# Second convolution of a two-block model: sums of products on TensorE, the step factor a group ahead, logits in place

**Profiler page.** How to read it: one execution, slowest core, us unless ns; L and a number is a source line. 1 busy time by engine, 2 the same in 40 slices (tenths; PEclk the granted TensorE clock), 3 DMA queues, 4 the chain that set the end, 5 groups by cost and what they waited for, 6 DMA issues and landing times.

```text
span 1353.5 us, 23988 instructions
## 1 busy us (share of the span) xinstructions
PE 1046.1 (77%) x6235; PEld 800.7 (59%) x6297; DVE 1013.8 (75%) x1723; ACT 917.4 (68%) x1752; POOL 746.6 (55%) x835
## 2 busy tenths in 40 slices
PE   5999999987998898888866516677668677876634
PEld 4888888876777777777754314444445444544412
DVE  3766666763777777677654566999999999999993
ACT  4666666642788888788876665777776777777640
POOL 4333333322465545555440347887888788788701
PEclk9999999986999989899976656766766767667657
DMA  3222222222344334343338012222222222227400
GB/s 78 49 59 61 62 62 62 62 48 62 71 101 91 89 84 91 80 93 78 72 78 126 5 29 46 47 50 59 54 47 54 62 47 48 62 53 126 78 16 8
DMA packets 331059, 86.28 MB, mean 64 GB/s; under 512 B 325978, under 2 KB 330632, under 8 KB 331016
## 3 DMA queue, kind: packets, MB, share of 16 engines
q1 hardware_dynamic: 329784, 85.13, 29.3%
q0 software_dynamic: 512, 0.53, 0.2%
q10 hardware_dynamic: 720, 0.12, 0.0%
HBM read 60.30 MB, written 25.43 MB: 63 GB/s over the span
## 4 chain that ended last, share of the span: by engine, by line
PE 46%; ACT 18%; DVE 15%; issue 11%; POOL 6%; DMA 2%; ACTq 1%; DVEq 0%; POOLq 0%; SPq 0%
PE bank L749 9%; PE bank L728 8%; PE bank L919 7%; DVE bank L1581 4%; PE bank L695 3%; ACT L1106 3%; ACT L1105 3%; PE bank L738 3%; DVE zone L1584 3%; PE bank L659 3%; PE bank L714 3%; PE bank L705 2%; PE bank L914 2%; DVE bank L1584 2%; ACT logits L1002 1%
## 5 line engine op out<-in xcount | busy, mean ns | idle before, releaser
L524 POOL TENSOR_TENSOR zone<-zone 128x512 f32<-128x512 f32 x128 | 136.3, 1065 | 187.4 <-ACT zone L977 180.7
L534 POOL TENSOR_TENSOR zone<-zone 128x512 f32<-128x512 f32 x64 | 81.2, 1269 | 187.6 <-DVE zone L1409 187.6
L517 POOL TENSOR_TENSOR zone<-zone 128x512 f32<-128x512 f32 x128 | 140.5, 1097 | 78.6 <-DVE zone L1374 69.5
L919 PE MATMUL bank<-Wgblk,zone 128*128 128x128 f32 x768 | 178.5, 405 | 0.0
L919 PEld LDWEIGHTS bank<-Wgblk,zone 128*128 128x128 f32 x768 | 154.0, 298 | 37.1 <-issue 37.1
L728 PE MATMUL bank<-zone 64*128 64x128 f32 x1024 | 150.3, 288 | 12.1 <-issue 6.9
L728 PEld LDWEIGHTS bank<-zone 64*128 64x128 f32 x1024 | 125.6, 190 | 37.6 <-issue 37.6
L749 PE MATMUL bank<-zone 128*128 128x64 f32 x1024 | 131.6, 285 | 10.3 <-ACT zone L1030 10.3
L749 PEld LDWEIGHTS bank<-zone 128*128 128x128 f32 x1024 | 129.2, 205 | 11.4 <-ACT zone L1030 11.3
L1386 DVE TENSOR_REDUCE zone<-zone 128x8 f32<-128x512 f32 x128 | 86.9, 679 | 51.4 <-ACT zone L967 51.2
L967 ACT ACTIVATE zone<-zone 128x512 f32<-128x512 f32 x128 | 80.2, 627 | 61.0 <-POOL zone L517 60.9
(11 more groups left out here) (215 smaller groups left out, 2597.1 us busy)
## 6 DMA issues: line engine op xcount, KB each, us to landing
zone<-in_x SPq DMA_DIRECT2D x192, 128.0 KB, 2.4
zone<-x_d SPq DMA_DIRECT2D x128, 128.0 KB, 2.4
head_d<-zone SPq DMA_DIRECT2D x64, 128.0 KB, 2.0
zone<-head_d SPq DMA_DIRECT2D x64, 128.0 KB, 2.5
x_d<-zone SPq DMA_DIRECT2D x64, 128.0 KB, 2.1
out<-zone SPq DMA_DIRECT2D x64, 128.0 KB, 2.1
zone<-in_L_ffn_weight SPq DMA_DIRECT2D x8, 512.0 KB, 10.3
A<-in_L_ffn_weight SPq DMA_DIRECT2D x4, 512.0 KB, 6.6
```

Source lines behind the costliest of these rows:

```text
L517: nc.gpsimd.tensor_tensor(flat(r.dst[m]), flat(r.src[m]), across(r.stats[m][:, 1, :]), ALU.subtract)\
L524: nc.gpsimd.tensor_tensor(flat(r.dst[m]), flat(r.dst[m]), across(r.stats[m][:, 4, :]), ALU.mult)\
L919: mm = nc.tensor.matmul(o[:, c], xT[m][:, c], Wgblk[:, w, :], start=False, stop=i == G - 1)
```

**Timings so far.**

- median of 3 runs: 1355.89 us (1355.3 to 1363.5)
- the profiled execution: 1355.33 us, span 1353.5 us, mean granted TensorE clock 0.824
- busy over the span: PE 1046.1, DVE 1013.8, ACT 917.4, POOL 746.6 us
- the stretch 900 to 1200 us, all second convolution, per 100 us: PE 73 to 75, DVE 94, ACT 73 to 74, POOL 82 us; granted clock 0.69 to 0.70
- last operation of a group (L1655, new rows): 32 times, the first starts at 839.3 us, the last at 1294.7 us
- L695, one 128x512 f32 product as two instructions, 300 to 500 us: 36 instructions, 21.1 us busy

**Computes.**

```python
forget_gate = sigmoid(x_ri @ Wf + bf + 2.0)
input_gate = sigmoid(x_ri @ Wi + bi)
delta = softplus(x_ri @ Wd + bd) * 0.1
...
Bx_r = Br * x_r - Bi_ * x_i
Bx_i = Br * x_i + Bi_ * x_r
inp_r = delta[..., :c] * input_gate[..., :c] * Bx_r
inp_i = delta[..., c:] * input_gate[..., c:] * Bx_i
def step(h_state, _):
    h_r, h_i = h_state
    Ah_r = Ar * h_r - Ai * h_i
    Ah_i = Ar * h_i + Ai * h_r
    return ((fg_r * Ah_r + inp_r, fg_i * Ah_i + inp_i), None)
(h_r, h_i), _ = scan(step, (0, 0), None, length=16)
...
logits = einsum('bsd,ed->bse', layernorm(t), gate_w) + gate_b
probs = softmax(logits, axis=1)
vals, idx = top_k(probs.transpose(0, 2, 1), 8)
```

**Modification.**

- `complex_sum` on TensorE adds the four GpSimd products of a complex product into `big` in PSUM, by matmuls with the identity and the negated identity: once for the input (`bx`, out of `n_`) and once for the own term (`mu`, out of `m_`). GpSimd's two sums and VectorE's two go.
- t - d is made by two more matmuls into `beta`; ScalarE takes its logarithm at the end of the step before, behind the squares of t and d. VectorE's subtraction goes, and its product t * V2 waits for the logarithm. V2 moves to PSUM.
- delta times input gate (`m0`) is computed by VectorE one group ahead, in SBUF; the product of gate and beta (`gf`) goes to SBUF.
- GpSimd computes the next group's products with B before this group's products with A.
- VectorE writes the logits of the second expert layer straight into place, and ScalarE's copy goes; the bias is added to the eight top values.
- On TensorE the third gate's matmuls come behind the own term's sum.

```diff
@@ -185,15 +186,16 @@

         taken[0] = rows_end
         gl = [carve(3, K, C) for _ in range(2)]
-        bx = [carve(K, C) for _ in range(2)]
-        mu, ua = carve(K, C), carve(K, C)
+        bx = carve(K, C)
+        gf, ua, m0 = carve(K, C), carve(K, C), carve(K, C)
         m_, n_ = ([carve(K, CH) for _ in range(4)] for _ in range(2))
         tr, de = ([carve(K, CH) for _ in range(2)] for _ in range(2))
-        d2, d4, d8, V2, V4, V8, inv, y_, a0 = (carve(K, CH) for _ in range(9))
+        d2, d4, d8, V4, V8, inv, y_, a0 = (carve(K, CH) for _ in range(8))
+        V2 = bank[:, 6, K * C // 2:].rearrange("p (k c) -> p k c", k=K)
         big = psR.rearrange("p (k c) -> p k c", k=K)
         quad = psQ.rearrange("p (k c) -> p k c", k=K)
         pw, beta = (psCo[:, i * K * CH:(i + 1) * K * CH].rearrange("p (k c) -> p k c", k=K) for i in range(2))
-        rstd_e, scaled = carve(G * P // 2), carve(G * P // 2)
+        rstd_e = carve(G * P // 2)
         tsqT = tsq.rearrange("p k c -> p (k c)")

...
@@ -584,32 +586,29 @@
             def conv1(st):
                 if st.on(2):
                     scale(st, 2, 2, INPUT)
-                if st.on():
-                    pool.wait_ge(s["vector_did"], v_did(st, "u"))
-                    pool.nop(nofuse=True)
-                    u = by_image(bx[st.slot()])
-                    for i, (p, h) in enumerate(((Are, re), (Aim, im), (Are, im), (Aim, re))):
-                        nc.gpsimd.tensor_tensor(by_image(m_[i]), plane(p, st), u[:, :, :, h], ALU.mult)\
-                            .then_inc(s["own_did"], 1)
                 if st.on(1):
                     m = st.slot(1)
                     xr = by_image(flat(xn[m]))
                     pool.wait_ge(s["plane_sb"], CHUNKS * 2)
                     pool.wait_ge(s["xn"], 2 * NG + st.group(1) + 1)
                     if st.on(0):
-                        pool.wait_ge(s["ahead_did"], ahead_did(st, "bx_i"))
-                    if st.on(-1):
-                        pool.wait_ge(s["vector_did"], v_did(st, "ua", -1))
+                        pool.wait_ge(s["bx_ps"], st.group() + 1)
                     for i, (p, h) in enumerate(((Bre, re), (Bim, im), (Bre, im), (Bim, re))):
                         nc.gpsimd.tensor_tensor(by_image(n_[i]), plane(p, st, 1), xr[:, :, :, h], ALU.mult)\
                             .then_inc(s["ahead_did"], 1)
-                    pool.wait_ge(s["ahead_did"], ahead_did(st, "m2", 1))
-                    nc.gpsimd.tensor_tensor(bx[m][:, :, re], n_[0], n_[1], ALU.subtract).then_inc(s["ahead_did"], 1)
+                if st.on():
+                    pool.wait_ge(s["vector_did"], v_did(st, "u"))
+                    pool.nop(nofuse=True)
+                    u = by_image(bx)
+                    for i, (p, h) in enumerate(((Are, re), (Aim, im), (Are, im), (Aim, re))):
+                        nc.gpsimd.tensor_tensor(by_image(m_[i]), plane(p, st), u[:, :, :, h], ALU.mult)\
+                            .then_inc(s["own_did"], 1)
+                if st.on(1):
                     pool.wait_ge(s["ahead_did"], ahead_did(st, "m4", 1))
-                    nc.gpsimd.tensor_tensor(bx[m][:, :, im], n_[2], n_[3], ALU.add).then_inc(s["ahead_did"], 1)
                 if st.on(3):
                     centre(st, 3, 2, INPUT)
                 if st.on(1):
+                    m = st.slot(1)
                     fr, fm = gl[m][:, 0, :, re], gl[m][:, 0, :, im]
...
@@ -904,12 +903,20 @@

             experts(0)

+            def complex_sum(products, done):
+                for half, w, v, first in ((re, negated, 1, True), (re, ident, 0, False), (im, ident, 2, True), (im, ident, 3, False)):
+                    mm = nc.tensor.matmul(big[:, :, half], w[:, :], products[v], start=first, stop=not first)
+                mm.then_inc(s[done], 1)
+
             def gates(st, k):
                 m, g = st.slot(k), 2 * NG + st.group(k)
                 pe.wait_ge(s["xT"], g + 1)
-                if st.on(k - 1):
-                    pe.wait_ge(s["soft"], st.group(k))
                 for w in range(3):
+                    if st.on(k - 1):
+                        pe.wait_ge(s["soft" if w == 2 else "grown"], st.group(k))
+                    if w == 2 and st.on():
+                        pe.wait_ge(s["own_did"], own_did(st, "p4"))
+                        complex_sum(m_, "mu_ps")
                     o = bank[:, GATES + w, :]
                     nc.tensor.matmul(o.rearrange("p (g q) -> p g q", g=G), ones16[:, :],
                                      bgtrio[:, w, :, :].rearrange("p b c -> p (b c)").unsqueeze(1).broadcast_to([PARTS, G, P]),
@@ -920,6 +927,17 @@
                 mm.then_inc(s["gates_ps"], 1)

             def conv1(st):
+                if st.on():
+                    if st.on(-1):
+                        pe.wait_ge(s["rows_new"], NG + st.group())
+                    pe.wait_ge(s["ahead_did"], ahead_did(st, "m4"))
+                    complex_sum(n_, "bx_ps")
+                if st.on():
+                    if st.on(-1):
+                        pe.wait_ge(s["vector_did"], v_did(st, "ua", -1))
+                    pe.wait_ge(s["ahead_did"], ahead_did(st, "d"))
+                    nc.tensor.matmul(beta, ident[:, :], tr[st.slot()], start=True, stop=False)
+                    nc.tensor.matmul(beta, negated[:, :], de[st.slot()], start=False, stop=True).then_inc(s["det_ps"], 1)
                 if st.on(-1):
                     m, g = st.slot(-1), st.group(-1)
                     pe.wait_ge(s["rows_new"], NG + g + 1)
@@ -934,7 +952,7 @@
                 if st.on(-1):
                     pe.wait_ge(s["tT"], NG + g + 1)
                     if st.on(-2):
-                        pe.wait_ge(s["scaled"], g)
+                        pe.wait_ge(s["logits"], NG + g)
                     nc.tensor.matmul(psV, centred[:, :], tT.rearrange("p g i -> p (g i)"), start=True, stop=True)\
                         .then_inc(s["centred_ps"], 1)
                     pe.wait_ge(s["tsqT"], g + 1)
@@ -947,6 +965,9 @@
                     mm.then_inc(s["logits_ps"], 1)
                 if st.on(2):
                     gates(st, 2)
+                elif st.on():
+                    pe.wait_ge(s["own_did"], own_did(st, "p4"))
+                    complex_sum(m_, "mu_ps")

             pe.wait_ge(s["negated"], 1)
             pe.wait_ge(s["bias"], 3 * PARTS)
@@ -994,13 +1015,12 @@
                     act.wait_ge(s["logits_ps"], g)
                 nc.scalar.activation(tT.rearrange("p g i -> p (g i)"), psX, ACT.Identity).then_inc(s["tT"], 1)

-            def copy_logits(st, k, t):
-                g = (t - 1) * NG + st.group(k)
-                act.wait_ge(s["logits_ps" if t == 1 else "scaled"], g + 1 if t == 1 else st.group(k) + 1)
+            def copy_logits(st, k):
+                act.wait_ge(s["logits_ps"], st.group(k) + 1)
                 act.wait_ge(s["late_in"], 16 * LATE)
                 to = logits[:, :].rearrange("p (i j) -> p j i", j=N)[:, bass.ds(G * st.group(k), G), :]
-                nc.scalar.activation(to, (psS[1][:, 0:G * P // 2] if t == 1 else scaled).rearrange("p (g i) -> p g i", g=G), ACT.Identity,
-                                     bias=gbcol[:, t - 1:t]).then_inc(s["logits"], 1)
+                nc.scalar.activation(to, psS[1][:, 0:G * P // 2].rearrange("p (g i) -> p g i", g=G), ACT.Identity,
+                                     bias=gbcol[:, 0:1]).then_inc(s["logits"], 1)

             def copy_y(st, k, t):
                 m, g = st.slot(k), t * NG + st.group(k)
@@ -1077,7 +1097,7 @@
                 if st.on(-2):
                     copy_pT(st, -2, 1, 0)
                 if st.on(-7):
-                    copy_logits(st, -7, 1)
+                    copy_logits(st, -7)
                 if st.on(-2):
                     copy_pT(st, -2, 1, 1)
                 if st.on(1):
@@ -1127,6 +1147,7 @@
             act.wait_ge(s["const_in"], 16 * EARLY)
             for a in range(HALF):
                 nc.scalar.activation(ident4[:, a, :], ident[:, :], ACT.Identity)
+            nc.scalar.activation(negated[:, :], ident[:, :], ACT.Identity, scale=-1.0)
             nc.scalar.activation(masked[:, :], ident[:, :], ACT.Identity, scale=MASKED).then_inc(s["masks"], 1)
             act.wait_ge(s["w_ps"], 1)
             nc.scalar.activation(w1T[:, :, :].rearrange("p a b -> p (a b)"), psX[0:C, 0:3 * C], ACT.Identity)
@@ -1235,10 +1256,8 @@
                 if st.on(2):
                     rstd(st, 2, 2, INPUT)
                 if st.on():
-                    act.wait_ge(s["vector_did"], v_did(st, "V2"))
+                    act.wait_ge(s["vector_did"], v_did(st, "p4"))
                     square(quad, V2)
-                    act.wait_ge(s["vector_did"], v_did(st, "D"))
-                    nc.scalar.activation(inv, inv, ACT.Ln, bias=2.0, scale=-2.0).then_inc(s["lnd"], 1)
                     act.wait_ge(s["lnd"], st.group() + 1)
```

(74 more changed lines are left out.)

**Outcome.** New time over old: 1.071, so slower.

The changed kernel takes 1456.22 us (median of 4, 1453.2 to 1459.0) against 1358.76 us for the kernel before in the same comparison (4 runs): 1.071 times as long, 95% interval 1.067 to 1.076, so 97 us slower.

The account below looks back on a forecast made before the run. The prediction took VectorE to bound the kernel before, and a serial loop through the engines after the change: 3.5 us more a group over 31 groups, 109 us, giving 1465 us, range 1380 to 1540.

Parts of the forecast that it names:

- a loop through all four engines: Second convolution, one group's new rows to the next: 18.4 us at full clock, 3.7 more than 14.7, taken as 3.5.
- VectorE's two waits: Six added matmuls plus a logarithm before VectorE's first product of the next group; four more matmuls before the last combination.
- Fewer operations on VectorE: Second convolution: three 128x256 operations of 0.78 us leave VectorE, about 2.3 us a group, easing contention with GpSimd.
- Gates' exponential: Begins 8.0 us after new rows end, with product u now in that stretch; 7.4 us in the kernel before.
- End of the tokens' square: Exponential and square of the tokens end 1.9 us after the exponential's start, at 9.9 us after new rows.
- End of two gate banks: TensorE makes logits (1.1 us), then two gate banks, only after the tokens' square; done at 14.0 us.
- End of the own term's sum: TensorE's complex sum for the own term, behind two gate banks, ends 16.3 us after new rows.
- New rows end: Three dependent VectorE operations of 0.7 us follow the own term's sum and close the loop at 18.4 us.
- a complex sum: On TensorE, f32 matmuls of 256 columns at about 0.57 us each: 2.3 us at full clock.
- a gate bank: On TensorE, eight f32 instructions plus the bias matmul: estimated 1.5 us at full clock.
- logarithm and product: After sum and t - d, these bring VectorE where it was before about 4.5 us after new rows end.
- The other side: TensorE's order hides its waits, clock stays full, VectorE's work decides: 12.8 us a group, about 1297 us; over 1% faster 0.12.

**Why the prediction was right.**

The forecast was 1465 us, out of a loop through all four engines that would be 3.5 us longer in each of 31 groups; 1456.22 us was measured. The loop was forecast rightly but for one link, and so were VectorE's two waits in it. That the total came within 9 us is in part luck: a loop forecast too long and a clock left out of the sum, both below, nearly cancelled.

- **The cause.** The slowdown comes from the place of the new matmuls, not from their number. TensorE computes t - d behind the input's sum, and that waits for the new rows of the group before; VectorE's first product waits for the logarithm of t - d. So VectorE stood idle 2.6 us a group on the mean (82.0 us in all). With the two matmuls of t - d moved ahead of the input's sum, and nothing else changed, the kernel fell from 1456.22 to 1369.06 us, where the kernel before took 1358.8 to 1359.8: 87 of the 97 us lost. With the swap the granted clock of the stage was also higher, 0.97 instead of 0.92 on the mean, and four groups instead of twelve were lengthened by the low clock, so a part of the 87 us came that way.
- **Fewer operations on VectorE, forecast as no help.** This held. VectorE's work in the 31 groups fell from 427.4 to 352.9 us, and its idle time rose from 28 to 202 us. With the own term's sum put back on VectorE, which gave it 53.5 us more to do in these groups, the kernel took 1427.0 us, 29 less: VectorE was no longer the limit, and in the changed kernel it had waited 97.1 us for TensorE to make that sum.
- **Why relief made the kernel slower.** Before, VectorE was 94% busy, so work taken off it could have counted. With the same work in a better order on TensorE and GpSimd some of it did: 13.89 us a group instead of 14.69, where 2.4 us a group had been taken off VectorE. The change as it stands put a trip to TensorE and back between two groups and another one before the last combination. The Trainium skill, page "Perfetto Trace Analysis", section "Identifying the Most-Contended Engine", advises to optimize the engine of the highest occupancy first; the same page, under "Optimization Strategy", looks for the gaps on it and the instruction that releases each. In this case the first advice chooses VectorE, and relieving it in this way cost 97 us; the second one, on the changed kernel, shows the loss: the two gaps of 2.6 and 2.5 us, with the logarithm and the complex sum named at them.
- **The steps of the forecast loop, from the end of new rows, at full clock.** Gates' exponential: forecast 8.0, measured 7.25. End of the tokens' square: 9.9 and 9.2. End of two gate banks: 14.0 and 13.1. End of the own term's sum: 16.3 and 14.9. New rows end: 18.4 and 17.1. These points came in the forecast order, and the sizes were too large: a complex sum took 2.0 us and not 2.3 (eight instructions, 1.99 us in the chain), t - d 0.9 and not 1.1, a gate bank 1.40 and not 1.5 (1112.75 to 1114.15), and logarithm and product were done 3.95 us after new rows, not 4.5.
- **The term that was missing.** The sum was made at full clock with 3.5 us a group; at full clock the excess was about 2.5 (17.1 to 17.4 against 14.69), some 78 us in 31 groups. The other 22 us are twelve groups at a granted clock of 0.75 to 0.91, where the spacing of new rows rose to 17.9 to 20.6 us. The forecast said that the loss would be larger at the low clock but put nothing on it in the sum; its oversized loop stood in for it, by luck. Two stretches of the changed kernel, 16 us each (TensorE, weight loads, VectorE, ScalarE, GpSimd, clock):

```profile
1036.00:1052.00 16.00, 11.13 (x64) 8.41 (x65) 10.53 (x22) 8.77 (x20) 9.02 (x13) 1.00 0.21 49
1068.00:1084.00 16.00, 12.74 (x49) 8.03 (x49) 9.64 (x21) 9.21 (x19) 10.34 (x14) 0.68 0.07 16
```

 At the clock of 0.68 TensorE is busy longer for fewer instructions, and VectorE's wait for the own term's sum was 5.45 us (before 1082.49) instead of 2.50.
- **A link that the forecast left out.** The logarithm also delays ScalarE's next work: its rstd for the inputs comes behind it, then GpSimd's scaling, for which GpSimd idled 7.0 us (before 1107.15), then the transposes and the gates' exponential. The chain of waits runs through this branch and not through VectorE's product. VectorE's chain would have let the exponential begin about 0.3 us earlier in the group read here (its V8, ready at 1109.11, is squared at 1109.44, behind the transposed inputs' copy), so leaving the branch out hardly shifted the sum.
- **The other side.** The forecast's way to a faster kernel was that TensorE's order hides its waits; it put 12.8 us a group and 1297 us on it, without a sum for the 12.8; VectorE's work measured 11.4 us a group (352.9 in 31). The order of this change does not hide them. An order that hides most of them exists: with t - d ahead, the products with A first and the own term's sum ahead of the logits, all the work being kept, the kernel took 1333.22 us, 0.980 (0.976 to 0.985) times the kernel before, at 13.89 us a group. It did not come to 12.8 us, and neither VectorE's nor TensorE's work alone explains why: they are busy 11.4 and 11.9 us a group. There too a loop through TensorE, ScalarE and GpSimd returns after 13.9 us, and TensorE waits about 1 us a group in it for GpSimd's products with A.
- **GpSimd's new order** is neither gain nor loss: with the old order alone put back the kernel took 1451.07 us, 1.064 to 1.075 times the kernel before, where the changed kernel has 1.067 to 1.076. The own term's sum waited behind two gate banks on TensorE, not for GpSimd.

**What to carry to other kernels.**

When work moves from the busiest engine to another, write down the loop that returns to itself from one tile to the next, with every engine it passes, and add up the trip in series; busy shares do not show it. On an engine with a list in program order, put first what can start earliest (here t - d, which waits for the product `ua` of the tile before but not for its new rows), then what waits longer: one swap of two blocks was worth 87 us. It may also pay to put a sum in such a list where its operands become ready, not behind independent work: here it stood behind two gate banks, and with it ahead of the logits and GpSimd's order put back the kernel won another 36 us. Which of the two won them was not separated.

**What the runs showed of the hardware.**

- TensorE was granted a higher clock in the changed kernel, where it had more to do a group (12.7 instead of 10.6 us busy), and its old work became cheaper. Between the first and last new rows it was granted 0.70 of full speed before and 0.92 after, with nearly the same busy share, 72% (327.6 of 455.4 us) before and 71% (394.7 of 555.2 us) after. A gate bank took 2.54 us at the granted clock of 0.50 before (1106.32 to 1108.86) and 1.40 us at 1.00 after. The Trainium skill, page "TensorE: Matmul & The Clock Gate", section "What's actually happening", lets recent activity choose between 1.2 and 2.4 GHz; the trace shows both levels, and that the mean busy share alone does not tell which is granted. With t - d ahead two pairs of groups in 31 ran long (18.0 and 16.3 us, at 0.81 and 0.90); with all three reorderings none did from the second group to the fifth from the end, at 13.8 to 14.1 us a group and a clock of 1.00. What starts a fall in clock was not isolated.
- VectorE's 128x256 operation with both inputs and the output in SBUF took 0.78 us on the mean in the kernel before, beside a GpSimd that was 82% busy, and 0.42 us where GpSimd did nothing (L1528 at 1325.29, L1534 at 1327.33). Those with one operand in PSUM took 0.43 us beside busy GpSimd. After the change t * V2 reads V2 from PSUM and takes 0.43 us, where it took 0.69. With the own term's sum back on VectorE its product with both inputs in SBUF, 128x512, took 1.20 us and not 0.70. That agrees with the Trainium skill, page "GPSIMD Engine Reference", section "Specifications": GpSimd's SBUF interfaces are shared with VectorE, and instructions of VectorE with two SBUF inputs contend.
- Writing the 128x256 logits straight into place, 512 bytes apart, cost VectorE 0.60 us, where writing them side by side had cost 0.415.
